# Graph convolution with session scores: SP fetches one row tile in 96 of layer 1 by single transfers

**Profiler page.** The page is one execution under the profiler, slowest core; times in us unless marked ns, Lnnn a source line. Parts: engine busy times, 40 slices in busy tenths (PEclk is TensorE's granted clock), DMA queues, the critical chain, the costliest instruction groups (busy, mean ns, idle before and its releaser), DMA issues.

```text
span 11469.0 us, 128374 instructions
## 1 busy us (share of the span) xinstructions
PE 6399.0 (56%) x33706; PEld 5647.2 (49%) x33706; DVE 7816.1 (68%) x18755; ACT 1291.8 (11%) x1188; POOL 7678.2 (67%) x8024
## 2 busy tenths in 40 slices
PE   3011555656565555555555555555555555555499
PEld 3011555555555555555555555555555555555344
DVE  9999999899998555555555555555555555555654
ACT  2433222222220000000000000000000000000344
POOL 0001777777777777777777777777777777777664
PEclk9855777777777778777777777777777777777799
DMA  0000222222222222222222222222222222322287
GB/s 20 0 0 19 54 55 54 53 54 53 54 54 63 62 61 62 61 62 62 62 61 58 59 58 58 58 58 58 58 59 58 58 58 58 97 62 62 62 299 296
DMA packets 801884, 763.28 MB, mean 67 GB/s; under 512 B 520979, under 2 KB 634260, under 8 KB 801430
## 3 DMA queue, kind: packets, MB, share of 16 engines
q0 software_dynamic: 256512, 525.85, 17.6%
q1 hardware_dynamic: 468050, 190.76, 5.9%
q10 hardware_dynamic: 77124, 44.34, 1.3%
HBM read 562.34 MB, written 198.00 MB: 66 GB/s over the span
## 4 chain that ended last, share of the span: by engine, by line
POOL 41%; issue 21%; PE 16%; DMA 11%; DVE 10%; ACT 1%; POOLq 0%; DVEq 0%; SPq 0%; ACTq 0%
POOL room L565 41%; PE banks L667 12%; DMA room<-in_emb,edges 5%; DMA room<-h_table,edges 5%; PE banks L746 2%; DVE table L1179 2%; DVE table L1176 2%; DVE table L1210 1%; DVE table L1213 1%; DMA out_scores<-room 1%; DVE table L1198 1%; PE banks L609 0%; PE banks L630 0%; DVE room L1490 0%; DVE table L1322 0%
## 5 line engine op out<-in xcount | busy, mean ns | idle before, releaser
L667 PE MATMUL banks<-room 128*128 128x128 f32 x30464 | 5540.7, 357 | 4107.6 <-DMA room<-h_table,edges 2024.1
L667 PEld LDWEIGHTS banks<-room 128*128 128x128 f32 x30464 | 5108.7, 262 | 4538.8 <-DMA room<-in_emb,edges 1995.8
L1322 DVE TENSOR_TENSOR table<-table,banks 128x256 f32 x7616 | 3145.5, 413 | 3308.9 <-PE banks L667 3275.9
L565 POOL DMA_INDIRECT room<-in_emb,edges x3808 | 3654.8, 960 | 2264.1 <-DMA tile_place<-tile_places 1103.9
L565 POOL DMA_INDIRECT room<-h_table,edges x3808 | 3619.6, 951 | 1177.0 <-issue 1053.8
L1297 DVE TENSOR_SCALAR room<-row_f,edges 128x256 f32<-128x256 f32 x7616 | 3171.2, 417 | 13.1 <-DMA h_table<-table 9.9
L939 ACT ACTIVATE room<-table 128x896 f32 (+1 forms) x42 | 39.8, 949 | 4805.6 <-DVE table L1322 4797.1
L589 POOL DMA_INDIRECT room<-g_table,room x400 | 402.6, 1006 | 232.1 <-issue 119.5
L746 PE MATMUL banks<-table,room 128*128 (+1 forms) x1184 | 516.8, 592 | 9.6 <-ACT room L976 9.3
L630 PE MATMUL banks<-ident,table 128*128 128x128 f32 x208 | 48.0, 419 | 780.1 <-DVE table L1182 773.2
L630 PEld LDWEIGHTS banks<-ident,table 128*128 128x128 f32 x208 | 40.4, 221 | 786.2 <-issue 455.9
(11 more groups left out here) (190 smaller groups left out, 2651.1 us busy)
## 6 DMA issues: line engine op xcount, KB each, us to landing
out_scores<-room SPq DMA_DIRECT2D x288, 512.0 KB, 3.4
room<-in_emb,edges POOLq DMA_INDIRECT x3808
room<-h_table,edges POOLq DMA_INDIRECT x3808
room<-in_emb SPq DMA_DIRECT2D x98, 192.0 KB, 2.6
edges<-sorted_edges SPq DMA_DIRECT2D x952, 12.0 KB
tile_place<-tile_places SPq DMA_DIRECT2D x952, 0.0 KB
h_table<-table ACTq DMA_DIRECT2D x4, 2432.0 KB
g_table<-table ACTq DMA_DIRECT2D x4, 2432.0 KB, 11.5
```

What stands on the lines that cost most here:

```text
L565: pool.indirect_dma_start(rows[:, q % 4 * QUARTER + t, :], None, source, bass.IndirectOffsetOnAxis(edges[q // 2][:, at:at + 1], 0),).then_ ...
L667: last = pe.matmul(product_ps(q, t)[:, h * DIM:(h + 1) * DIM], places[:, (q % 2) * QUARTER + t, h * P:(h + 1) * P], rows[:, q % 4 * QUARTE ...
L1322: dve.tensor_tensor(into, into, product_ps(q, t), ALU.add).then_inc(folds[y] if t < QUARTER - 1 else folded[y][q % 4], 1)
```

**Old kernel.**

| what | value |
|---|---|
| median of 3 executions | 11484.71 us (11479.97 to 11488.85) |
| profiled execution | 11470.84 us |
| its span in the trace | 11469.0 us |
| granted TensorE clock, mean share of full speed | 0.776 |
| VectorE busy | 7816.1 us (68%) |
| GpSimd (POOL) busy | 7678.2 us (67%) |
| TensorE busy, matmul | 6399.0 us (56%) |
| chain of work that ended last, by engine | POOL 41%, issue 21%, PE 16%, DMA 11%, DVE 10% |
| software DMA queue (gathers) | 17.6% of the 16 DMA engines |

**Reference program.**

```python
def _global_item_conv(emb, rows, cols, vals, layers):     # layers = 2
    n = emb.shape[0]                                      # 37501, 128 features
    h = emb
    acc = emb
    for _ in range(layers):
        h = jax.ops.segment_sum(vals[:, None] * h[cols], rows, num_segments=n)
        acc = acc + h
    return acc / (layers + 1)

hidden = g[items]                                         # 1024 sessions of 50 items
seq_hidden = jnp.take_along_axis(hidden, alias_inputs[:, :, None], axis=1)
...                                                       # attention over the 50 items
scores = (12.0 * _normalize(sess_emb)) @ _normalize(g).T  # 1024 x 37501
```

**Modification.** In layer 1 the bodies go in strides of three, 39 strides and two bodies over. GpSimd leaves out the last tile of each stride, the 96th. SP copies that tile's 128 source indices from DRAM into one partition, loads them four at a time into registers, and issues 128 transfers of one 512-byte row each from `h1_table` into a buffer of its own, `own_row`. These transfers are spread over ten stretches between the edge loads of the stride, from after the second to before the twelfth. The second edge load of each stride waits in addition for the index copy and for TensorE to have used the row tile of the stride before. TensorE waits for the single transfers on four semaphores and takes the tile from `own_row`. The arithmetic is unchanged.

```diff
@@ -54,6 +54,7 @@
 HALF_TILES = 2 * QUARTER
+STRIDE = 3
 PAD_TILES = -(-BINS * (P - 1) // P)
@@ -64,6 +65,8 @@
 HEAD_TILES = 2 * BODY_TILES
+STRIDES = BODIES // STRIDE
+LOADED = 4
@@ -172,6 +175,16 @@
     return value if isinstance(value, int) else engine.to_reg(value)
+def each_stride(engine, body):
+    @each_turn(engine, STRIDES)
+    def _(j):
+        for b in range(STRIDE):
+            body(j * STRIDE + b, j, b)
+    for i in range(STRIDES * STRIDE, BODIES):
+        body(i, STRIDES, i - STRIDES * STRIDE)
@@ -269,6 +282,8 @@
         emb_part = side[:, 0:EMB_BLOCKS * DIM].rearrange("p (j d) -> p j d", d=DIM)
+        own_row = side[:, 512:512 + DIM]
+        own_index = side[0:1, 1024:1024 + P].bitcast(I32)
         NW = NORM_BLOCKS * DIM
@@ -394,6 +409,8 @@
         h1_written = sem("h1_written")
+        index_in = sem("index_in")
+        own_in = [sem(f"own_in{k}") for k in range(4)]
         items_picked = sem("items_picked")
@@ -479,14 +496,32 @@
-            def load_edges(y, i):
-                for h in range(4):
-                    wait_past(sp, folded[y][(2 * h + 1) % 4], i * 2 + ((2 * h + 1) // 4 - 1))
+            def load_edges_of(y, i, h, own_turn=None):
+                if own_turn is not None:
+                    index_so_far = held(sp, own_turn * 16 + 16)
+                    uses_so_far = held(sp, own_turn * (2 * STRIDE))
+                    folds_so_far = held(sp, i * 2 + ((2 * h + 1) // 4 - 1))
+                    sp.wait_ge(h1_written, 16 * len(PIECES))
+                    sp.wait_ge(index_in, index_so_far)
+                    wait_past(sp, products[1][3], uses_so_far)
+                    wait_past(sp, folded[y][(2 * h + 1) % 4], folds_so_far)
                     tiles = bass.ds(i * BODY_TILES + h * HALF_TILES, HALF_TILES)
                     sp.dma_start(tile_place[h][:, :], places_v[:, tiles]).then_inc(edges_in[y][h], 16)
+                    return
+                wait_past(sp, folded[y][(2 * h + 1) % 4], i * 2 + ((2 * h + 1) // 4 - 1))
+                tiles = bass.ds(i * BODY_TILES + h * HALF_TILES, HALF_TILES)
+                sp.dma_start(edges[h][:, :].rearrange("p (w t) -> p w t", w=PLANES),
+                             sorted_v[:, :, tiles]).then_inc(edges_in[y][h], 16)
+                sp.dma_start(tile_place[h][:, :], places_v[:, tiles]).then_inc(edges_in[y][h], 16)
+            def load_edges(y, i):
+                for h in range(4):
+                    load_edges_of(y, i, h)
@@ -505,15 +540,54 @@
-            @each_turn(sp, EMB_TURNS)
-            def _(i):
-                load_edges(1, i)
+            def load_emb(i):
-            with sp.Fori(EMB_TURNS, BODIES) as i:
-                load_edges(1, i)
+            def load_index(j):
+                tile = bass.ds(j * (STRIDE * BODY_TILES) + STRIDE * BODY_TILES - 1, 1)
+                sp.dma_start(own_index, sorted_v[:, 0, tile].rearrange("p t -> t p"), allow_slow_non_contiguous=True).then_inc(index_in, 16)
+            def load_rows(part, parts):
+                for p in range(part * P // parts // LOADED * LOADED, (part + 1) * P // parts // LOADED * LOADED, LOADED):
+                    _, row = nc.values_load_multi_w_load_instructions(
+                        own_index[:, p:p + LOADED], engines=[sp.engine], min_val=0, max_val=N_NODES - 1,
+                        skip_runtime_bounds_check_because="the sources are clamped on the chip")
+                    for n in range(LOADED):
+                        sp.dma_start(own_row[p + n:p + n + 1, :], h1_table[bass.ds(row[n], 1), :]
+                                     ).then_inc(own_in[(p + n) // (P // 4)], 16)
+            def load_body(i, j, b, with_emb):
+                own = not isinstance(j, int) or j < STRIDES
+                if own and b == 0:
+                    wait_past(sp, own_in[3], j * (16 * P // 4))
+                    load_index(j)
+                for h in range(4):
+                    first = own and (b, h) == (0, 1)
+                    load_edges_of(1, i, h, j if first else None)
+                    if own and (b, h) not in ((0, 0), (STRIDE - 1, 3)):
+                        load_rows(b * 4 + h - 1, STRIDE * 4 - 2)
+                if with_emb:
+                    load_emb(i)
+            EMB_STRIDES = EMB_TURNS // STRIDE
+            @each_turn(sp, EMB_STRIDES)
+            def _(j):
+                for b in range(STRIDE):
+                    load_body(j * STRIDE + b, j, b, True)
+            for b in range(STRIDE):
+                load_body(EMB_STRIDES * STRIDE + b, EMB_STRIDES, b, EMB_STRIDES * STRIDE + b < EMB_TURNS)
+            with sp.Fori(EMB_STRIDES + 1, STRIDES) as j:
+                for b in range(STRIDE):
+                    load_body(j * STRIDE + b, j, b, False)
+            for i in range(STRIDES * STRIDE, BODIES):
+                load_body(i, STRIDES, i - STRIDES * STRIDE, False)
@@ -546,30 +620,30 @@
-            def gather_rows(y, source):
-                @each_turn(pool, BODIES)
-                def _(i):
-                    edges_so_far = held(pool, (i + 1) * 32)
-                    uses_so_far = [held(pool, i * 2 + k) for k in range(2)]
-                    for q in range(BODY_GROUPS):
-                        if y:
-                            pool.wait_ge(h1_written, 16 * len(PIECES))
-                        else:
-                            pool.wait_ge(heads_saved[0], HEADS)
-                        pool.wait_ge(edges_in[y][q // 2], edges_so_far)
-                        wait_past(pool, products[y][q % 4], uses_so_far[q // 4])
-                        for t in range(QUARTER):
-                            at = q % 2 * QUARTER + t
-                            pool.indirect_dma_start(
-                                rows[:, q % 4 * QUARTER + t, :], None, source,
-                                bass.IndirectOffsetOnAxis(edges[q // 2][:, at:at + 1], 0),
-                            ).then_inc(gathered[y][q % 4], 16)
-            gather_rows(0, emb)
-            gather_rows(1, h1_table)
+            def gather_body(y, source, i, all_but_last):
+                edges_so_far = held(pool, (i + 1) * 32)
+                uses_so_far = [held(pool, i * 2 + k) for k in range(2)]
+                for q in range(BODY_GROUPS):
+                    if y:
+                        pool.wait_ge(h1_written, 16 * len(PIECES))
+                    else:
+                        pool.wait_ge(heads_saved[0], HEADS)
+                    pool.wait_ge(edges_in[y][q // 2], edges_so_far)
+                    wait_past(pool, products[y][q % 4], uses_so_far[q // 4])
+                    for t in range(QUARTER - (all_but_last and q == BODY_GROUPS - 1)):
+                        at = q % 2 * QUARTER + t
+                        pool.indirect_dma_start(
+                            rows[:, q % 4 * QUARTER + t, :], None, source,
+                            bass.IndirectOffsetOnAxis(edges[q // 2][:, at:at + 1], 0),
+                        ).then_inc(gathered[y][q % 4], 16)
+            @each_turn(pool, BODIES)
+            def _(i):
+                gather_body(0, emb, i, False)
+            each_stride(pool, lambda i, j, b: gather_body(1, h1_table, i, b == STRIDE - 1))
@@ -657,8 +731,17 @@
-            def multiply(y, i, q):
-                pe.wait_ge(gathered[y][q % 4], i * (32 * QUARTER) + (q // 4 + 1) * (16 * QUARTER))
+            def multiply(y, i, q, j=0, b=None):
+                own_now = b == STRIDE - 1 and q == BODY_GROUPS - 1
+                if b is not None and q % 4 == 3:
+                    before = j * (STRIDE * 32 * QUARTER - 16) + b * (32 * QUARTER)
+                else:
+                    before = i * (32 * QUARTER)
+                pe.wait_ge(gathered[y][q % 4], before + (q // 4 + 1) * (16 * QUARTER) - 16 * own_now)
+                if own_now:
+                    for k in range(4):
+                        pe.wait_ge(own_in[k], j * (16 * P // 4) + 16 * P // 4)
                 pe.wait_ge(weights_made[y][q % 4], i * 2 + (q // 4 + 1))
@@ -667,7 +750,8 @@
                             places[:, (q % 2) * QUARTER + t, h * P:(h + 1) * P],
-                            rows[:, q % 4 * QUARTER + t, :], start=True, stop=True)
+                            own_row if own_now and t == QUARTER - 1 else rows[:, q % 4 * QUARTER + t, :],
+                            start=True, stop=True)
                 last.then_inc(products[y][q % 4], 1)
@@ -685,10 +769,11 @@
-            @each_turn(pe, BODIES)
-            def _(i):
+            def multiply_body(i, j, b):
                 for q in range(BODY_GROUPS):
-                    multiply(1, i, q)
+                    multiply(1, i, q, j, b)
+            each_stride(pe, multiply_body)
```

**Effect.** The edit hardly moved the run time (-0.37%).

The changed kernel takes 11446.28 us (median of 6 executions, 11441.11 to 11448.18) against 11487.97 us before (6, 11479.97 to 11497.20): 41.7 us less, ratio 0.9963 with a 95% interval of 0.9952 to 0.9975.

What follows compares the result with a forecast made beforehand. The prediction took GpSimd's gathers in layer 1, at 1.26 us a tile, to set the pace: 11484.7 - 49 (39 gathers removed) + 8 (stalls) = 11444 us, between 11430 and 11600 us.

Steps and rivals of the forecast that it cites:

- 8 us for stalls: In layer 1, edges may reach GpSimd late because each stride's second edge load waits for TensorE: 8 us added.
- GpSimd's rate: In layer 1, GpSimd's gathers set the pace at 1.26 us a tile; 39 fewer give 49 us.
- The other engines follow with room to spare: In layer 1, GpSimd's waits for TensorE, 83.5 us in 3800 us, showed TensorE and VectorE following with room.
- SP's sum: Per stride of 120 us in layer 1, SP needs 63 + 11 + 12 = 86 us, perhaps 100 us with address computing.
- A single transfer: On SP in layer 1, each of 128 single-row transfers a stride takes 0.49 us, 63 us together.
- The load of four registers: On SP in layer 1, each of 32 register loads a stride takes 0.34 us, 11 us together.
- The strongest way to the other side: SP's register-addressed transfers queue at 0.95 to 1.18 us, 151 us a stride, kernel near 12650 us; slower by over 0.2%: 0.28.

**Why the prediction was right.**

The prediction was that taking 39 of 3808 gathers off GpSimd gives back 39 x 1.26 = 49 us, less 8 us for stalls, and that SP's 128 single transfers a stride fit behind the gathers: 11444 us, against 11446.3 us measured (11488.0 us before). The mechanism held; that the number came within 3 us is partly luck, since the median before the change alone moved from 11484.7 us (three executions) to 11488.0 us (six) and the interval of the measured gain is some 26 us wide.

- **The main cause is GpSimd's rate.** Layer 1 is a row of gathers, 0.95 us each with 0.30 us between them, and everything else follows them. Leaving out the 39 gathers alone, with nobody fetching the rows, gave 45.3 us; leaving out 119 gave 148.1 us, 1.24 us each. With all gathers kept and SP's transfers beside them the kernel took 10.4 us more than before instead of 41.7 us less. So the gain comes from the gathers left out, not from the new form of the loops.
- **The other engines follow with room to spare.** That was read from waits of GpSimd for TensorE in pieces of 0.3 us. It holds three times as far: with 119 tiles left out these waits were still 0.3 us at most, 125.9 us in all against 103.6 us before.
- **SP's sum was about right, with its terms off in opposite ways.** The prediction had 86 us, up to 100 us with addresses computed; the trace shows 95.5 us of a stride of 119.4 us. A single transfer was priced at 0.49 us, from two plain loads at the start, and took 0.40 to 0.45 us. The load of four registers was priced at 0.34 us, from a gap of VectorE, and took 0.56 us on SP. That gap was misread: the load isn't in it, and that VectorE's own load takes 0.342 us as well looks like chance. Transfers, register loads and edge loads come to 128 x 0.42 + 32 x 0.56 + 12 x 1.2 = 54 + 18 + 14 = 86 us; the other 9 us or so, which the prediction didn't count, are input loads, the index copy, the turn of SP's loop (some 3 us), a wait of 1.1 us and a few slower transfers. The Trainium skill, on the page "DMA: Bandwidth & Descriptors", section "Latency and other measured facts", gives about 600 ns as the floor of a `tensor_load`. SP's loads, 553 to 578 ns, are near it; VectorE's, 0.342 us, lie well under it, so it is no floor for every engine.
- **The stalls were real but sat in one place.** The prediction allowed 8 us for edges that come late because the second edge load of a stride waits for TensorE. In 38 of 39 strides GpSimd stood no longer than its ordinary 0.3 us. In one it stood 5.6 us, while writes of the final table took 87% of the time of the 16 DMA engines and that edge load needed 6.4 us to land instead of 2.2 to 2.6 us; 4742.7 us for the layer with SP's transfers against 4734.8 us without them is mostly this. With a second buffer for SP's rows, the two used in turn, which loosens the wait, the stall is gone (4732.1 us). The rest of the difference is a few us, the size by which the untouched layer 0 differs from execution to execution, and isn't explained further. So the 8 us of the prediction were about the right size, but as one stall, not a little in every stride.
- **The strongest way to the other side didn't come, as it was put.** It was that register-addressed transfers queue at the 0.95 to 1.18 us that edge loads took one behind another at the start of layer 1. In the changed kernel 97% of them followed one another in less than 0.5 us, at a median of 0.41 us. The price of 0.95 to 1.18 us belongs to full DMA engines: it was read while the writes of `h1_table` took 99.8% of them, and in the middle of the layer the same edge loads take 0.55 and 0.41 us. With a second row buffer, where single rows did meet the long writes of the final table (94% of the engines), two in three went out 0.89 to 1.10 us apart; in the changed kernel SP happened to be waiting then, which was luck. The limit that this rival stood for is close, too. With strides of two bodies the same change was 1066 us slower than the kernel before: SP needs about 88 us a stride where GpSimd needs 63 x 1.26 = 79 us, and the wait for the row tile adds a round through the last edge load, the last gathers and TensorE on top. A second row buffer took about 630 us of that away, and 437 us stayed as SP's own work.
- **Why SP can pay for it at all:** 128 rows cost SP some 72 us with their register loads (32 x 2.25 us), against 1.26 us for one gather on GpSimd. The exchange is worth it only because SP had been waiting (4114 us from 5900 to 10700 us in the kernel before). The Trainium skill, same page, section "Issuing engines are not separate DMA queues", says that issuing from several engines saves the time of the issuing sequencer alone, since the same 16 DMA engines carry all of it, and that this time is usually small. The first half agrees: the mean gather is 952 ns with and without SP's transfers, and the issue time is what was saved. What is usual in the second half isn't so here: GpSimd's issue time, 1.26 us a tile, makes up the length of the layer.

One reading of the profile after would have misled. Its chain of work that ended last (the page) gives SP a tenth of the span:

```profile
POOL 33%; issue 20%; PE 14%; DMA 12%; SPq 10%; DVE 10%; ACT 1%; POOLq 0%; DVEq 0%; ACTq 0%
```

That is some 1140 us through SP, whose transfers cost the layer 8 us in all (4742.7 us against 4734.8 us without them). A likely reason, not tested, is that SP is at work for most of each stride, and its second edge load lands in most strides only some 3.5 us before GpSimd needs it, so a chain can be followed back through SP as well as through GpSimd.

**What to carry to other kernels.**

Where one engine issues transfers at a fixed rate and sets the pace, each transfer moved to an idle issuer gives its full issue time, however dear it is there, as long as the idle engine's sum stays under the time between; count that sum from rows of that engine itself, taken at a time when the DMA engines are as full as they will be. Then look for waits that the move adds in the idle engine's own program: an engine that works in order holds its other loads back behind them, and the wait and the work add up once the slack is gone. A gain that fits at one ratio can be a loss of 9% at the next one.

**What the runs showed of the hardware that was not expected.**

SP loads four registers in 0.56 us, VectorE in 0.34 us. Single-row transfers of 512 bytes at addresses in registers went out at 0.40 to 0.45 us one behind another, and mostly at 0.89 to 1.10 us while another queue's writes took 94% of the DMA engines. SP's long loop also moves more code: the queue q14 of instructions carried 339 packets (2.78 MB) after the change, 112 (0.92 MB) before and 116 (0.95 MB) without SP's part. With it the loop's turn got longer: from the branch to SP's next instruction 2.9 us passed after the change and 0.12 us before (medians of 36 and 113 turns from 5950 to 10500 us). In the turns at 8065.6 and 8185.0 us an instruction packet started within that time, while none started in the kernel before from 8000 to 8320 us; that the packet is what SP waits for is likely but not shown. In the changed kernel no cost of it shows, as SP has 24 us to spare in a stride; where SP's work is the limit, with strides of two bodies and two row buffers, a stride with a turn was 2.9 us longer than one without (89.2 and 86.3 us).
